# Twelve gathers in flight on six landing semaphores, in place of six on three

## What was changed

The number of `landed` semaphores and the distance of the wait both go from 3 pairs to 6. VectorE waits before a sum for the last six pairs of the unit, where it waited for the last three. `end_block` resets LANES semaphores, six now.

```diff
-FLIGHT = ("indices_ready", "weights_done", "landed0", "landed1", "landed2", "rows_weighed", "rows_used",
+FLIGHT = ("indices_ready", "weights_done", "landed0", "landed1", "landed2", "landed3", "landed4", "landed5", "rows_weighed", "rows_used",
           "stage_done", "stage_open", "loaded")
 SLOTS = 4
 HG = 2
@@ -68,8 +68,8 @@
 ROW_US = 1.26
 SUM_US = 2.6
 LAND_US = 8.0
-LANES = 3
-FLYING = 3
+LANES = 6
+FLYING = 6
@@ -192,7 +192,7 @@
         rows = self.got[slot][:, :, :]
-        for pair in range(RG * (n + 1) // 2 - FLYING, RG * (n + 1) // 2):
+        for pair in range(RG * (n + 1) // 2 - LANES, RG * (n + 1) // 2):
             self.landed(dve, pair)
```

## The computation

```python
h = (x @ W_in.T).reshape(B, T, H, HD)              # H = 8, HD = 32
scores_a = jnp.einsum('bthd,hsd->bths', h, keys_a)
scores_b = jnp.einsum('bthd,hsd->bths', h, keys_b)
top_a_s, top_a_i = jax.lax.top_k(scores_a, K)      # K = 16
top_b_s, top_b_i = jax.lax.top_k(scores_b, K)
prod_s = top_a_s[..., :, None] + top_b_s[..., None, :]
prod_i = top_a_i[..., :, None] * S + top_b_i[..., None, :]
...
top_weights = jax.nn.softmax(top_scores, axis=-1)
sel_v = expert_v[top_expert_idx]                   # rows of a 16384 x 32 table
...
weighted_v = jnp.einsum('bthk,bthkd->bthd', top_weights, sel_v)
```

## Baseline

| what | value |
|---|---|
| measured time, median of 3 | 12153.09 us |
| profiled execution, its own time | 12201.4 us |
| its span in the trace | 12199.4 us |
| POOL (GpSimd) busy | 8021.2 us (66%), of it 8012.4 us in the gathers of L180, mean 978 ns |
| DVE (VectorE) busy | 6881.6 us (56%) |
| PE (TensorE) busy | 4942.7 us (41%) |
| ACT (ScalarE) busy | 2406.5 us (20%) |
| chain that ended last, by line | POOL got L180 60%, issue 20%, DMA got 7% |
| software queue of the gathers | 262144 packets, 134.74 MB, 6.6% of the 16 engines' span |
| q1, loads and stores of the other stages | 175032 packets, 154.61 MB, 7.5% of it |

### One profiled run, no edit

One profiled execution on the slowest core, in us unless ns is written; L12 is line 12 of the kernel. 1 busy time (PEld: TensorE's weight loads), 2 busy tenths in 40 slices (PEclk: granted clock), 3 DMA queues, 4 the chain that ended last, 5 costly groups with the idle time before them and its releaser, 6 DMA issues.

```text
span 12199.4 us, 91808 instructions
## 1 busy us (share of the span) xinstructions
PE 4942.7 (41%) x25608; PEld 2508.3 (21%) x25608; DVE 6881.6 (56%) x22792; ACT 2406.5 (20%) x3237; POOL 8021.2 (66%) x8232
## 2 busy tenths in 40 slices
PE   6788416771474077713670367513660000110000
PEld 3433202320232034212330123202230000100000
DVE  5456685558765965587549556486559200383001
ACT  3253203240132032401230132301230000000000
POOL 0000276776767767777677777777677777777776
PEclk8797657795686577856685677756775555555555
DMA  2202002200120032101200212001200000000000
GB/s 44 35 8 31 7 19 42 47 18 18 23 41 17 15 50 44 18 17 26 41 17 13 39 29 45 19 17 23 40 17 13 20 13 13 17 19 15 13 13 15
DMA packets 439128, 296.40 MB, mean 24 GB/s; under 512 B 190700, under 2 KB 400044, under 8 KB 438380
## 3 DMA queue, kind: packets, MB, share of 16 engines
q1 hardware_dynamic: 175032, 154.61, 7.5%
q0 software_dynamic: 262144, 134.74, 6.6%
q10 hardware_dynamic: 1440, 1.18, 0.0%
HBM read 204.96 MB, written 6.72 MB: 17 GB/s over the span
## 4 chain that ended last, share of the span: by engine, by line
POOL 60%; issue 20%; DMA 8%; PE 7%; DVE 4%; ACT 1%; SPq 0%; ACTq 0%; POOLq 0%; DVEq 0%
POOL got L180 60%; DMA got<-in_L_ffn_expert_v,expert 7%; PE ps L1410 1%; PE ps L1393 1%; PE ps L1358 1%; DVE a_part L1514 1%; PE ps L488 0%; PE ps L601 0%; PE ps L613 0%; ACT a_ex L1459 0%; PE ps L358 0%; PE ps L766 0%; PE ps L1396 0%; PE ps L1430 0%; DVE ln_stats L340 0%
## 5 line engine op out<-in xcount | busy, mean ns | idle before, releaser
L180 POOL DMA_INDIRECT got<-in_L_ffn_expert_v,expert x8192 | 8012.4, 978 | 4148.1 <-issue 2410.2
L199 DVE TENSOR_TENSOR got<-got,wt 128x1024 f32<-128x1024 f32 x256 | 314.9, 1230 | 2460.6 <-DMA got<-in_L_ffn_expert_v,expert 2456.1
L1459 ACT ACTIVATE a_ex<-ps 128x1024 f32<-128x1024 f32 (+2 forms) x1408 | 1319.2, 964 | 1242.9 <-PE ps L1393 868.5
L1514 DVE TENSOR_REDUCE a_part<-ps 128x1 f32<-128x512 f32 (+3 forms) x2304 | 1367.0, 640 | 324.8 <-PE ps L1358 317.7
L1786 PE MATMUL ps<-ident,merged 128*128 128x128 f32 x128 | 36.0, 390 | 3518.6 <-DVE merged L203 2300.0
L1358 PE MATMUL ps<-a_ka,a_qa 96*128 96x512 bf16 (+11 forms) x3584 | 1026.3, 370 | 680.0 <-DVE a_part L1514 350.2
L1393 PE MATMUL ps<-a_qa,a_ka 99*128 99x512 bf16 (+12 forms) x3584 | 877.5, 337 | 32.9 <-DMA a_qa<-a_mt 20.3
L1410 PE MATMUL ps<-a_ex,a_va 128*32 128x512 f32 (+3 forms) x5632 | 749.0, 605 | 60.2 <-ACT a_ex L1459 59.7
L1786 PEld LDWEIGHTS ps<-ident,merged 128*128 128x128 f32 x128 | 20.7, 192 | 3536.1 <-DVE merged L203 2147.5
L1618 PE MATMUL ps<-p_keys,p_hT 32*128 32x256 f32 x1024 | 118.6, 602 | 1341.3 <-ACT p_score L1638 1334.8
L1358 PEld LDWEIGHTS ps<-a_ka,a_qa 96*128 96x128 bf16 (+3 forms) x3584 | 336.0, 103 | 1272.3 <-DVE a_part L1514 688.0
(11 more groups left out here) (317 smaller groups left out, 9588.8 us busy)
## 6 DMA issues: line engine op xcount, KB each, us to landing
got<-in_L_ffn_expert_v,expert POOLq DMA_INDIRECT x8192
a_qa<-a_parts SPq DMA_DIRECT2D x288, 128.0 KB, 6.4
a_ka<-a_parts SPq DMA_DIRECT2D x288, 128.0 KB, 7.7
e_w<-in_L_ffn_W SPq DMA_DIRECT2D x64, 128.0 KB
e_w<-in_L_ffn_W SPq DMA_DIRECT2D x8, 1024.0 KB
p_wi<-in_L_ffn_W_inT SPq DMA_DIRECT2D x12, 256.0 KB
p_wo<-in_L_ffn_W_outT SPq DMA_DIRECT2D x12, 256.0 KB
x<-in_L_attn_x SPq DMA_DIRECT2D x2, 1024.0 KB
```

The lines of the kernel that those rows point to most:

```text
L180: pool.indirect_dma_start(self.got[slot][:, j, :], None, self.a["L3_ffn_expert_v"], bass.IndirectOffsetOnAxis(self.expert[:, i, col:col + ...
L199: dve.tensor_tensor(rows, rows, self.wt[:, i % RING, HG * part:HG * part + HG, :].rearrange("p h k -> p (h k)") .unsqueeze(2).broadcast_to ...
L1459: act.activation(ex[:, 2 * (n // 2 % 2) + pair, :, 0:width], ps[:, 2 * (n % 2):2 * (n % 2) + 2, 0:width], ACT.Exp, scale=0.25).then_inc(s[ ...
L1514: dve.tensor_reduce(dst, bank, AX.X, ALU.max).then_inc(s["freed"], 1)
```

## On the chip

New time over old: 0.9888, so faster.

The changed kernel took 12018.32 us (median of 4 runs, 12011.75 to 12028.38) against 12153.11 us before: 134.8 us or 1.1% less, ratio 0.9888 with a 95% interval of 0.9877 to 0.9900. Measured a second time, beside fresh runs of the kernel before, it gave 12048.08 us against 12195.52 us, ratio 0.9875 (0.9858 to 0.9892). The first time lies in the forecast's range of 11,985 to 12,120 us, 25 us under its middle of 12,043 us.

What follows compares the result with a forecast made beforehand. GpSimd issuing 8192 gathers one after another was taken as the bound; of 190 us of landing waits, 27 us would be lost again, and two thirds of the remaining 163 us saved: 12,153 - 110 = 12,043 us, range 11,985 to 12,120.

Steps and rivals of the forecast that it cites:

- What bounds the kernel: GpSimd issuing gathers one after another, 10,729 us of the span; the change acts only on about 190 us of landing waits.
- The sizes of flight and cover: In attention's load bursts, six gathers cover about 7.5 us, a landing takes 13 to 20 us, and twelve cover 15 us.
- The sum of the forecast: Time before less the expected saving: 12,153 - 110 = 12,043 us.
- the first starvation for indices: GpSimd's wait for the experts' indices; 27 us saved ahead of it was expected to turn into a longer wait there.
- Two thirds of 163 us: Share of GpSimd's landing waits taken as saved, 110 us; 163 us is what 190 us leaves without the 27 us.
- a queue limited in rate: If the gathers' queue rate is the limit, twelve return 7.5 us per burst, some 75 us over about ten bursts.
- The rival in which a deeper backlog stretches the gathers: More queued descriptors lengthen gathers while stalls move from wait into instruction: about 12,320 us; slower was given 0.05.
- a doubled stretching: In the slower rival, gathers' time beyond 944 ns each, 280 us now, doubles with the deeper backlog of descriptors.
- the queue hold only six: No-change case: the queue itself holds only about six gathers, the wait then standing in the gather; within 0.2% given 0.16.

## Afterwards

### Why the prediction was right, and where a step of it missed

**What bounds the kernel: right.** GpSimd's issue of 8192 gathers sets the end, at about 1.25 us each, and the change acts only on the time in which it waited for a landing, 190 us beyond the ordinary gap of 0.30 us. After the change 35 us of it are left. The main cause of the gain is this: while attention loads its query and key operands the DMA engines are over 90% busy, and the landings that GpSimd then waited for took 12 to 18 us in one such burst and up to 28.85 us in another, against about 2.3 us outside. Six gathers in flight cover only 6.2 to 7.5 us of that, and GpSimd stood for the rest, up to 16.0 us at a time; twelve cover 13.7 to 15 us. In 65 us of such a burst GpSimd issued 28 gathers before and 47 after.

**The sizes of flight and cover: somewhat off.** The prediction had six gathers cover 7.5 us and a landing in a burst take 13 to 20 us. Landings are counted in pairs, and from the later gather of a pair to the start that waits for it there are only five steps of 1.25 us, 6.2 us. The landings went up to 28.85 us, beyond the 15 us that it gave to twelve. Both push the same way, toward waits that twelve in flight leave behind, and 35 us were left, the longest 7.0 us. The sum of the forecast did not use these two figures.

**That it is depth, and that it is those loads: shown.** With six semaphores but still six gathers in flight the ratio to the kernel before was 1.0003 and 196 us of waits stayed. With attention's operand loads cut to 8 of 1024 columns, six gathers in flight had no wait above the gap at all, and twelve then gave nothing (12112.4 against 12111.9 us). The cut also changed which experts are gathered, which by itself could change how long a landing takes; but in the kernel before 184.5 of the 190 us already stand beside the nine groups of these loads, in 592 us of the 10,729 us of gathers. With twenty-four in flight and the loads whole, no landing wait above the gap was left, and the kernel took 38 us less than with twelve, 24.5 us of it by the landing waits; the rest is in the time of the gathers themselves and its cause stays open.

The Trainium skill, page "DMA: Bandwidth & Descriptors", section "Issuing engines are not separate DMA queues", says that DMAs of all engines run on the same 16 DMA engines and interleave there; the trace agrees, with the two queues at 91.2% and 6.5% of the 16 engines in the burst. Section "Queues, rings and completion order" of the same page of the Trainium skill has each DMA engine go round the queues with work, a packet at a time. The trace fits with that as far as it goes: packets of gathers rose from 852 to 1504 in 65 us when more of them were queued, and those of the loads stayed (3883 and 3894). No run here shows the single turns, nor whether the packets that the profile counts are those of the page.

**The size: two steps missed, in the same direction.** The first is the claim that what is saved before the first starvation for indices is lost to a longer wait. The landing waits ahead of it shrank by 25.4 us above the gaps, and the wait for indices grew by only 5.3 us: from the first gather to the end of that wait it took 21.1 us less. The indices come from VectorE, which itself stood waiting for landings before its sums, 59.2 us before the change and 26.2 us after, so they moved forward with the gathers. The error was to take "waits for another engine" to mean "that engine is independent"; VectorE's waits in the kernel before already showed that it was not.

The second is the share of the waits that would go. Two thirds of 163 us, 110 us, was a guess between a full removal and a queue limited in rate, in which each burst would return just 7.5 us. The full 190 us were the base, and 155 us of them went, 82%. Less the 5.3 us by which the starvation grew, that should have shown as 150 us, and the two measurements gave 135 us (122 to 149 by the interval) and 147 us. The few microseconds between are within what the gathers' busy time scatters at one depth, up to 41 us between two profiled executions of one kernel on two chips. A rate-limited queue, at 7.5 us back for each of nine bursts, would have given about 68 us.

**What did not happen.** The rival in which a deeper backlog stretches the gathers and costs time did not come true: the gathers' mean was 978 to 981 ns with six in flight, 975 to 980 ns with twelve (986 ns with the loads cut) and 978 to 983 ns with twenty-four, where a doubled stretching would have made it 1012 ns. Nor does the queue hold only six, as the waits for landings went and did not turn up inside the gathers.

### What to carry to other kernels

Where an engine issues small transfers one after another and waits for one a fixed number back, compare the time that this number of issues covers with the landing time in the busiest stretch of the DMA engines, not in a quiet one: here 6.2 us were enough outside attention's load bursts, where a landing took about 2.3 us, and the bursts, with landings of up to 28.85 us, cost nearly all of the 190 us. Where landings are counted in groups, count from the last of the group. If a wait appears only in bursts beside bulk loads, count the issues that get through in a burst at two depths to tell time of flight from rate. And before writing off a saving as "lost in the next wait for another engine", look whether that engine itself waits for the thing that becomes faster.

### What the runs showed that was not expected

The gain did not end at twelve: with twenty-four in flight the landing waits went from 25 us to none, and GpSimd's gathers were not slower for it.

The mean of the same gathers differs by a few nanoseconds from one timing to another, which over 8192 of them is as much as a small change is worth: 8010.3 and 8051.2 us of busy time for the same program on two chips. Even side by side, one execution of the kernel with the cut loads and six in flight took 12070.27 us and the other three 12110.30 to 12114.66 us. The kernel before took 12153.11 us, 12235.63 us and 12195.52 us at its three timings, so only ratios to runs beside it told 38 us apart.
